# Turning gathered rows with TensorE's transpose mode in a fused adaLN and feed-forward kernel

**Trace summary.** The page is one execution under the profiler, slowest core; times in us unless marked ns, Lnnn a source line. Parts: engine busy times, 40 slices in busy tenths (PEclk is TensorE's granted clock), DMA queues, the critical chain, the costliest instruction groups (busy, mean ns, idle before and its releaser), DMA issues.

```text
span 159.3 us, 6881 instructions
## 1 busy us (share of the span) xinstructions
PE 149.9 (94%) x3159; PEld 90.8 (57%) x3159; DVE 83.2 (52%) x138; ACT 70.6 (44%) x79; POOL 46.8 (29%) x53
## 2 busy tenths in 40 slices
PE   7787999999999999999999999999999999999950
PEld 6654645566556666566666566665566665664320
DVE  1243165555566556665555566556655555664330
ACT  3855533444444443333444444433334444444500
POOL 3772004444443441122222222211222222222240
PEclk9999999999999999999999999999999999999999
DMA  4677449977777773211111101111111111011131
GB/s 114 162 238 251 136 126 318 359 263 263 266 228 244 256 232 113 72 66 70 70 70 66 56 33 51 70 70 66 70 70 70 66 70 64 35 43 70 66 132 66
DMA packets 7612, 20.51 MB, mean 129 GB/s; under 512 B 1184, under 2 KB 3616, under 8 KB 7584
## 3 DMA queue, kind: packets, MB, share of 16 engines
q0 software_dynamic: 4352, 16.78, 30.4%
q1 hardware_dynamic: 3088, 3.29, 6.8%
q10 hardware_dynamic: 144, 0.00, 0.1%
HBM read 11.67 MB, written 8.40 MB: 126 GB/s over the span
## 4 chain that ended last, share of the span: by engine, by line
PE 91%; ACT 2%; DVE 1%; issue 1%; POOLq 1%; POOL 1%; DVEq 0%
PE ps L462 36%; PE ps L483 33%; PE ps L438 9%; PE ps L416 8%; PE ps L340 2%; PE ps L492 1%; PE ps L381 1%; ACT L211 1%; POOLq L46 1%; ACT hid L240 1%; POOL out L189 1%; DVE g L318 0%; DVE t L299 0%; PE ps L364 0%; PE ps L394 0%
## 5 line engine op out<-in xcount | busy, mean ns | idle before, releaser
L240 ACT ACTIVATE hid<-ps 128x1024 f32<-128x1024 f32 x64 | 62.2, 1022 | 75.4 <-PE ps L462 75.4
L462 PE MATMUL ps<-t,up_w 64*64 64x512 f32 x512 | 63.4, 590 | 1.0 <-DVE t L299 0.7
L189 POOL DMA_INDIRECT out<-g,idx x32 | 30.9, 965 | 101.0 <-DVE g L312 98.6
L483 PE MATMUL ps<-hid,dn 64*64 64x512 f32 x480 | 58.7, 590 | 0.0
L312 DVE TENSOR_TENSOR g<-ps,g 128x512 f32<-128x512 f32 x60 | 41.2, 687 | 26.5 <-PE ps L483 26.5
L285 DVE COPY xp<-ps 128x512 f32<-128x512 f32 x30 | 20.8, 692 | 29.7 <-PE ps L416 29.7
L416 PEld LDWEIGHTS ps<-cond,g 64*64 64x64 f32 x1024 | 24.5, 134 | 13.9 <-issue 10.5
L438 PEld LDWEIGHTS ps<-mix_w,xp 64*64 64x64 f32 x1024 | 24.4, 134 | 13.7 <-issue 8.0
L462 PEld LDWEIGHTS ps<-t,up_w 64*64 64x64 f32 x512 | 22.1, 134 | 14.8 <-issue 14.8
L483 PEld LDWEIGHTS ps<-hid,dn 64*64 64x64 f32 x480 | 20.8, 134 | 13.8 <-issue 12.8
L299 DVE TENSOR_TENSOR t<-ps,mix_b 128x512 f32<-128x512 f32 x32 | 21.9, 683 | 5.4 <-PE ps L438 5.4
(11 more groups left out here) (42 smaller groups left out, 17.8 us busy)
## 6 DMA issues: line engine op xcount, KB each, us to landing
mix_b<-bias_dram SPq DMA_DIRECT2D x3, 256.0 KB, 3.9
up_w<-up_l SPq DMA_DIRECT2D x1, 512.0 KB
dn<-down_l SPq DMA_DIRECT2D x1, 512.0 KB, 6.6
out<-g,idx POOLq DMA_INDIRECT x32, 2.8
up_w<-up_l SPq DMA_DIRECT2D x2, 128.0 KB, 3.4
dn<-down_l SPq DMA_DIRECT2D x2, 128.0 KB, 5.0
up_w<-up_l SPq DMA_DIRECT2D x1, 256.0 KB, 2.8
dn<-down_l SPq DMA_DIRECT2D x1, 256.0 KB, 3.1
```

The lines of the kernel that those rows point to most:

```text
L189: pool.indirect_dma_start(out=out, out_offset=bass.IndirectOffsetOnAxis(ap=idx[:, c, q:q + 1], axis=0), in_=g[:, c, q, :], in_offset=None) ...
L240: nc.scalar.activation(hid[:, r % 2, c, :, :], ps[:, HB + 2 * c:HB + 2 * c + 2, :], ACT.Gelu).then_inc(s_gelu, 1)
L462: last = nc.tensor.matmul(ps[half(j), HB + 2 * n + e, :], up_w[half(e), c, n * P + j * DH:n * P + (j + 1) * DH], t[half(e), r % 2, :], sta ...
L483: last = nc.tensor.matmul(ps[half(e), YB + i, :], dn[half(i), c, e, n, :], hid[half(i), r % 2, n, e, :], start=(n == 0), stop=(n == MC - 1))
```

**Starting point.**

| | before |
|---|---|
| time, median of 3 runs | 161.61 us (161.48 to 164.68) |
| the profiled execution | 161.38 us, span 159.3 us |
| PE busy | 149.9 us (94%), 3159 matmuls |
| VectorE / ScalarE / GpSimd busy | 83.2 / 70.6 / 46.8 us |
| chain that ended last, by line | up (L462) 36%, down (L483) 33%, mix (L438) 9%, trans (L416) 8% |

**Task.**

```python
# x (32, 64, 1024), float32
h = gelu(cond_128 @ W0 + b0); h = gelu(h @ W1 + b1)
att = softmax(h @ W2 + b2)
agg_w = einsum('bk,koi->boi', att, weight[..., 0])      # (32, 64, 64), one matrix per batch entry
agg_b = att @ bias_k                                    # (32, 64)
y = einsum('boi,bih->boh', agg_w, x) + agg_b[:, :, None]
t = y.reshape(2048, 1024)[:, perm].reshape(2048, 16, 64)
t = einsum('bhd,hdm->bhm', t, up)                       # 64 -> 256 for each of 16 heads
t = gelu(t)
t = einsum('bhm,hmd->bhd', t, down)                     # 256 -> 64
out = x + t.reshape(2048, 1024)[:, argsort(perm)]
```

**Modification.** In `trans`, a batch pair's 64 features by 128 tokens were turned as two products (j = 0, 1) of 64 tokens each, with the gathered rows as the stationary operand and a 64 by 64 identity as the moving one. Both halves of the features (i) and both halves of the output partitions (j) together filled four 64 by 64 tiles of the array. Now one instruction in transpose mode takes all 128 tokens as the stationary operand, on a tile of 64 rows by 128 columns; two of these (i = 0, 1) fill the array. The 16 products per tile become 8 transposes, and the PSUM places that they write stay the same.

```diff
                 for a in range(PAIRS):
                     for i in range(2):
-                        for j in range(2):
-                            last = nc.tensor.matmul(ps[half(j), bank + i, a * DH:(a + 1) * DH],
-                                                    g[half(i), c, q, (2 * a + j) * CH:(2 * a + j + 1) * CH],
-                                                    cond[half(i), C_ID + i * DH:C_ID + (i + 1) * DH],
-                                                    start=True, stop=True)
+                        last = nc.tensor.transpose(ps[:, bank + i, a * DH:(a + 1) * DH],
+                                                   g[half(i), c, q, 2 * a * CH:(2 * a + 2) * CH],
+                                                   cond[half(i), C_ID + i * DH:C_ID + (i + 1) * DH])
                 last.then_inc(s_trans, 1)
```

**Forecast.** TensorE was taken to bound the steady state: `trans` at 0.23 us plus two changes of 0.06 gives 0.35 us, 0.11 less than before; over 31 tiles 3.4 us, so 161.6 - 3.4 = 158.2 us, range 153 to 165.

**After the run.** The kernel now needs 0.95% more time.

The changed kernel takes 163.03 us (median of 20 runs, 162.66 to 165.98), the kernel before 162.24 us (20 runs, 160.63 to 165.31). The ratio is 1.0095, with a 95% interval of 1.0067 to 1.0122: about 1.5 us slower. The ratio compares the fast runs alone (18 of the 20 of the changed kernel), which is why it says more than the 0.8 us between the two medians. The forecast was 158.2 us.

What follows compares the result with a forecast made beforehand.

Steps and rivals of the forecast that it cites:

- TensorE sets the round, so what `trans` loses or gains counts in full: Steady rounds: TensorE bounds them, and all 0.46 us of `trans` lies on the path that sets the end, in 32 tiles.
- VectorE does not take the gain back up to 0.3 us a round: Steady rounds: some 0.3 us of each can go before down waits for VectorE's second final, capping the gain near 9 us.
- A transpose is a single pass, and four turns cost 57 ns each, 0.23 us: In `trans`: eight single-pass transposes, two at a time, make four turns at the old 57 ns, 0.23 us.
- A change of tile shape costs 0.06 us, so 0.12 us for two: Around `trans`: 0.06 us for each of two changes, from a mix group taking 0.52 us in place of 0.46.
- The strongest way to the slower side: In `trans`: two-pass transposes (0.46 us), 0.15 us per shape change; each tile loses 0.30 us, 170.9 us; slower by over 2%: 20%.
- The other row at hand: Group at 8.05, 16 passes in eight turns, takes 0.61 us: 0.15 us for one change, the larger price.

**Why the prediction was wrong.**

The main cause of the measured loss: every round now changes TensorE's tile shape twice, from 64 by 64 to 64 by 128 and back, and these two changes cost about 0.3 us a round, more than the roughly 0.2 us that the transposes save. `trans` with its borders takes 0.55 us (0.39, and 0.16 that up and down lose) where it took 0.46; the round went from 4.36 to 4.45 us, and 29 rounds of that are 2.6 us.

Point by point:

- **"TensorE sets the round, so what `trans` loses or gains counts in full": right.** With half of the products left out of the kernel before, the round fell by 0.23 us and the kernel by 4.3%, to 154.97 us.
- **"VectorE does not take the gain back up to 0.3 us a round": right** as far as tried, by the same run, 0.23 us. The 0.3 us itself has no working: VectorE's second final ends at 84.89 and the next down would start near 85.36, which is 0.47 us, and how much of that can go was not tried beyond 0.23.
- **"A transpose is a single pass, and four turns cost 57 ns each, 0.23 us": right.** The profile has 256 matmuls for 256 transposes, and leaving out two of the four turns made `trans` shorter by 0.13 us, 0.065 us a turn: 0.26 us. That the wide weight load costs no more per turn was not to be taken for granted: with plain products on the same wide tiles a turn took about 0.11 us, and the kernel 184.67 us.
- **"A change of tile shape costs 0.06 us, so 0.12 us for two": this is the step that failed.** The two cost 0.29 us, by three parts: 0.11 us more before the first transpose (up's 1.83 us against 1.72), 0.13 us after the last turn and before down can start, and 0.05 us in down (1.77 us against 1.72). With 0.29 in place of 0.12 the sum is 0.26 + 0.29 = 0.55 us, and the forecast a loss of 0.09 us a round instead of a gain of 0.11. (It also counted 31 tiles; 29 are turned in the steady rounds.)
- **The strongest way to the slower side** was two passes for each transpose and 0.15 us for each change, 170.9 us. Its size for a change comes close to what was measured (0.29 us for two); its two passes were wrong.

Why 0.06 us came out too small: it was read from the length of the group *behind* a change, a mix group that took 0.52 us in place of 0.46. That part is small, as the 0.05 us of down are. Most of the cost stands in the rows *ahead* of a change: up is longer by 0.11 us, and 0.13 us of `trans` belong to no turn. The other row at hand, a group on 128 by 64 tiles with 0.15 us over its turns, stands ahead of a change as well as behind one, and twice 0.15 us is close to what was measured; that it is the same cost is not shown. The trace of the kernel before had one more row of this kind, the `trans` of the first tile, with a change of shape on either side:

```profile
7.42 0.69 PE L416 MATMUL ps<-cond,g 64*64 64x64 f32 x32
```

The group after it started at 8.05, so it took 0.63 us in place of 0.46, 0.17 us more. What up and down lose together in the changed kernel is 0.16 us.

That it is the shape and not transpose mode is shown by plain products on the 64 by 128 tiles: up and down lost the same 0.11 and 0.05 us. That the cost is per change and not per transpose is shown by leaving out half of the transposes: up and down did not move, and the kernel took 159.93 us, 3.1 us less than with all of them, where a cost in proportion to the transposes would have taken 8 us away. What TensorE does at the border is seen in the loads: before, the weights of `trans` were loaded 0.43 us ahead, under up's matmuls; now the first load and the first matmul start together, after 0.81 us without a load. It is not that a wide load could never overlap matmuls: inside the group the loads last about 0.14 us and each turn starts 0.06 us after the one before. The Trainium skill, page "TensorEngine Tiling (Array Packing)", section Key Properties, says that a change of tiling mode drains TensorE; the trace agrees, in that no weights are loaded ahead into `trans`, and two such changes cost 0.29 us here.

The loss in the rounds (2.5 us between the profiles) and the loss in the times (1.5 us) are not fully reconciled. The idea that the changed kernel wins 1 us back before the steady rounds was not borne out: with transposes in the first three tiles alone, the time was that of before (ratio 1.0007, 0.9969 to 1.0046). The ratio for transposes in the rounds alone, 1.0119, has an interval of 1.0054 to 1.0184 that holds both figures.

Not tried: transposes on the 64 by 64 tiles, which would need no change of shape. The Trainium skill, same page, section Restrictions, states that column tiling rules out transpose mode for float32 input; no run here shows it. Nor was an order of steps tried in which several tiles are turned between one pair of changes.

**What to carry to other kernels.**

Before a step is moved to another tile shape, count how often the stream of TensorE changes shape, and price each change from the rows: first start to first start of the group ahead as well as of the group behind it. A step of 0.46 us between two others has no room for 0.3 us of changes; a longer step, or several of them in a row, might; neither was tried. A saving in busy time (here 22.7 to 15.0 us for the group) says nothing of it, since the cost stands in the neighbours' rows.

**What the runs showed that was not expected.**

- On 64 by 128 tiles a turn of two float32 transposes takes 0.065 us and a turn of two float32 product passes about 0.11 us, over the same 64 moving columns; the weight loads last 138 and 188 ns. On 64 by 64 tiles a turn of four product passes takes 57 ns. The products seem to be held up by their weight loads, which are as wide as those of the transposes but last longer; the load was not isolated.
- The granted clock can read full (2.4 GHz) while TensorE runs at little over half the pace that it reaches at the same reading. The 18 bf16 matmuls that keep it busy before the first tile took 2.10 us in the changed kernel run again and 1.18 us in the kernel before, and the groups up to about 12 us were slow likewise (mix of the first tile 1.01 us, from 10.32 to 11.33, against 0.49); the profile's granted clock is 1.00 in both. In the eight profiled executions it went with the kernel: 2.10 us in all five executions (of four kernels) that run the first three `trans` on 64 by 128 tiles, 1.18 us in all three (of three kernels) that do not, though these 18 matmuls come ahead of the first `trans` and are the same in all. With so few executions chance is not ruled out, and why the pace differs is open.
